# A latent attention layer with its 32 turns written out, its context bound two products later, and its context's norm in the kernel's first block

## The chip, the cores and the metric

The kernel runs on one core of a Trainium2 chip. The metric is the device time of one execution in microseconds; the median of three runs is quoted. Five engines work side by side, each through its own queue in order: PE (TensorE, with PEld for its weight loads), DVE (VectorE), ACT (ScalarE), POOL (GpSimd) and SP (SyncE, which here only issues DMAs). They meet at semaphores. PE's results go to eight PSUM banks, which DVE and ACT read and POOL can't.

## The reference, cut to what matters

A stack of four pairs of layers, each a cross attention and a mixture of experts, on x of 4 x 512 rows of 128 and a context of 4 x 77 rows of 128. The change touches the third of the eight stages, the attention "L1" over latents:

```python
q = norm(x; inner) @ Wq                       # 16 heads of 64
k, v = concat(norm(context), norm(x)) @ Wkv   # 77 + 512 keys
q, k = rmsnorm(q) * qn_g, rmsnorm(k) * kn_g
p = softmax(q @ k.T * 64 ** -0.5, masked)
x = x + (p @ v) @ Wout + bout
```

Norms take the mean and the variance over the 128 features. All of it is float32; where the kernel splits a tensor into a high and a low part, it multiplies the parts in a faster format and adds three products.

## The kernel before

`program` runs one block for the constants (`constants`) and then the eight stages, with a barrier between them. `latent_attention` handles 8 pairs of heads times 4 batches as 32 *turns*; turn t is batch b = t % 4 of pair p = t // 4. A pair's two heads lie on the two halves of the partitions.

In a turn there are five *chunks* k: four of 128 token keys, and a fifth of the 77 context keys. For each chunk PE makes `scores` (into two of banks 0 to 3), ACT makes the exponentials (`exps`, into `probT`), POOL adds them up (`add`, four additions of 1024 columns a turn: chunks 0 and 1 together, then 2, 3 and 4), and PE multiplies them with v (`product`). A softmax needs an upper bound of its scores first. `bound` of chunk k is a coarser product of the next turn's q and k into banks 4 and 5, and DVE takes its row maxima (`read_bound`, a TENSOR_REDUCE). After the fifth, the context's, DVE combines them (`top_wide`), PE transposes that (side product MT) and DVE spreads it to `lead` (`take_lead`), which the scores subtract.

Everything else that PE must do for neighbouring turns goes through one bank, number 7, as *side products*, one after the other: KL and Q (k and q of turn t+2), NKL and NQL (their squared norms), V4 (v of turn t+1), SUM (column sums of turn t-1's exponentials), Y (turn t-1's output), MT, and for the next pair KC (b = 0), NKC (b = 1), VC (b = 2). PE starts one only when DVE or ACT has read the one before it. POOL splits the keys (`part_keys`: `k_high`, `k_low`) and in turns with b = 2 the context's keys (`part_context`); DVE scales and splits the queries (`part_queries`: `q_hat`, `q_high`, `q_low`).

The order is written out by hand, for eight turns, and a hardware loop runs these eight turns four times; every wait then counts from a register. The loop has no special first or last turns: turn 0 also does the side products and products of a turn -1, on cleared tiles, and turns 30 and 31 prepare turns 32 and 33, whose results nobody reads. The weights of the pair are copied within SBUF by two DMAs per pair (`move`) so that their address is constant.

Before the loop stands a prologue: context's norm (DVE, PE, ACT) first, then `norm` of x, the split weights on POOL, and the first two turns' side products, one bank each.

Of the kernel before, what the change touches and what calls it, by code (L numbers as in the profile page):

```python
# [23 lines left out]
P = 128  # L24
# [87 lines left out]
def constants(c):  # L112

    nc, d = c.nc, c.dram
    loaded, built = c.sem("loaded"), c.sem("built")
    counts = c.ctx.enter_context(nc.sbuf_tensor("counts", [P, 12], mybir.dt.int32))
    with nc.Block() as block:
        @block.sync
        def _(sp):
            sp.dma_start(c.resid[:], d["x"]).then_inc(loaded, 16)  # L120
            sp.dma_start(c.vecs[:], d["vecs"]).then_inc(loaded, 16)
            sp.dma_start(c.rows[:], d["rows"]).then_inc(loaded, 16)
            sp.dma_start(c.ctxT[:], d["ctxT"]).then_inc(loaded, 16)
            sp.wait_ge(loaded, 64)

        @block.gpsimd
        def _(pool):
# [15 lines left out]
            step(pool.memset(c.pairsum[64:128, 64:128], 1.0))  # L143


class Norm:
# [27 lines left out]
    def vector(self, dve):  # L174
# [32 lines left out]
        for b in range(BATCH if self.split else 0):  # L207
            self.wait(dve, b)
            at = slice(b * SEQ, (b + 1) * SEQ)
            step(dve.tensor_copy(self.high[:, at], c.normT[:, at]))  # L210
            dve.tensor_tensor(self.low[:, at], c.normT[:, at], self.high[:, at], ALU.subtract).then_inc(self.parted, 1)
# [10 lines left out]
    def scalar(self, act):  # L222
        act.wait_ge(self.var_ready, 1)
        act.activation(self.std[:], self.work[:, 1, :], ACT.Sqrt).then_inc(self.std_ready, 1)
        if self.inner_eps is not None:
            act.wait_ge(self.var_ready, 2)
            act.activation(self.std2[:], self.work[:, 2, :], ACT.Sqrt).then_inc(self.std_ready, 1)
        scale = self.rstd if self.inner_eps is None else self.scale
# [866 lines left out]
def latent_attention(c):  # L1095
# [7 lines left out]
    LOOP = 2 * BATCH  # L1103

    KL, Q, NKL, NQL, V4, SUM, Y, MT, KC, NKC, VC = range(11)
    BY_DVE = (KL, Q, Y, MT, KC)
    PROLOGUE = [(KC, 0), (VC, 2), (NKC, 1), (KL, 7), (Q, 6), (NKL, 3), (NQL, 0), (V4, 1), (KL, 2), (Q, 7), (NKL, 6), (NQL, 3), (MT, 7)]
    EXTRA = (KC, NKC, VC, None)
    LOOPED = [kind for j in range(LOOP) for kind in (KL, NKL, Q, SUM, NQL, V4, EXTRA[j % BATCH], Y, MT) if kind is not None]
    STARTS = [sum(9 - (i % BATCH == BATCH - 1) for i in range(j)) for j in range(LOOP + 1)]  # L1110
    AHEAD_EXPS, AHEAD_ADDS, AHEAD_PV = 6, 4, 5

    with ExitStack() as ctx:
        norm = Norm(c, ctx, "L1", inner_eps=1e-5, gain=c.vec("L1_lg"), shift=c.vec("L1_lb"), split=True)
# [19 lines left out]
        top_tok, top_ctx, top_wide = c.sb(ctx, "L1_top_tok", [P, 2, TPB]), c.sb(ctx, "L1_top_ctx", [P, 2, TPB]), c.sb(ctx, "L1_top_wide", [P, P])  # L1134
# [955 lines left out]
```

## Time and profile before

| | us |
|---|---|
| median of three runs | 2204.88 (2204.24 to 2206.1) |
| the profiled execution | 2210.48 |
| its span, first to last instruction | 2208.6 |
| latent attention in it | 409.3 to 1186.9 |
| PE, DVE, ACT, POOL busy, whole span | 87%, 57%, 39%, 31% |
| mean granted TensorE clock | 0.941 of 2.4 GHz |

The profile's page splits the span in slices and gives the costliest groups of instructions. For this change the trace itself is read: its timeline lists instructions of an engine by start and duration, with the idle time in front of each and what ended it.

### The profile page before, as it was taken

What the parts mean: (1) busy time and instruction counts of PE and PEld (TensorE: products, weight loads), DVE (VectorE), ACT (ScalarE), POOL (GpSimd) and SP (SyncE); (2) the same over time, 40 slices, a digit from 0 to 9 for tenths busy, and PEclk for the clock granted to TensorE, in tenths of its full rate; (3) what the DMA queues carried; (4) which work ended last, traced back from release to release, by engine and by line L of the source; (5) the groups of instructions that cost most, each with busy time, mean ns of one, the idle gap of its engine ahead of it and who ended that gap; (6) DMA issues with size and microseconds to landing.
All of it is one profiled execution on the core that took longest, in us unless ns stands there. A gap on an engine that the chain in (4) does not pass through costs nothing. (4 is left out here: it accounts for less than half of the span.)

```text
span 2208.6 us, 35547 instructions
## 1 busy us (share of the span) xinstructions
PE 1911.2 (87%) x12346; PEld 1335.2 (60%) x12346; DVE 1267.7 (57%) x2588; ACT 853.2 (39%) x1278; POOL 678.6 (31%) x458
## 2 busy tenths in 40 slices
PE   4978999479989989998996999959869999969798
PEld 2547999334444444444443788835546789947697
DVE  4755111556656565655665544459779975547533
ACT  2553434245545544554554222225510030045443
POOL 3321110335555564655563011033321222012110
PEclk9997999779999999999998899979979999979899
DMA  1000000100000000000000000000010000000000
GB/s 35 1 15 7 28 19 10 35 0 8 8 2 8 8 2 8 1 8 9 1 3 20 11 19 19 10 17 1 1 30 19 24 29 15 0 20 0 15 20 29
DMA packets 19844, 28.54 MB, mean 13 GB/s; under 512 B 3356, under 2 KB 13497, under 8 KB 19462
## 3 DMA queue, kind: packets, MB, share of 16 engines
q1 hardware_dynamic: 19718, 26.86, 3.9%
q8 instruction: 79, 1.29, 0.2%
q14 instruction: 47, 0.39, 0.1%
HBM read 23.71 MB, written 1.05 MB: 11 GB/s over the span
## 5 line engine op out<-in xcount | busy, mean ns | idle before, releaser
L1253 POOL TENSOR_TENSOR sb_L_total<-sb_L_total,sb_L_probT 128x1024 f32<-128x1024 f32 (+1 forms) x96 | 227.5, 2370 | 127.1 <-ACT sb_L_probT L1527 64.7
L1619 DVE TENSOR_REDUCE sb_L_top_tok<-banks 128x2 f32<-128x1024 f32 x132 | 161.8, 1226 | 81.2 <-PE banks L1339 81.1
L1525 ACT ACTIVATE sb_L_probT<-banks 128x1024 f32<-128x1024 f32 x128 | 130.0, 1015 | 120.1 <-PE banks L1370 112.3
L350 POOL TENSOR_TENSOR sb_L_prob<-sb_L_prob,sb_L_rsum 128x616 f32<-128x616 f32 (+1 forms) x96 | 98.1, 1045 | 227.0 <-DVE sb_L_rsum L566 227.0
L1380 PE MATMUL banks<-sb_L_probT,sb_L_v 128*64 128x512 f32 x520 | 138.2, 611 | 0.0
L1919 DVE SCALAR_TENSOR_TENSOR sb_L2f_hid<-banks,sb_L2f_weight,sb_L2f_hid 128x512 f32<-128x512 f32 x192 | 134.7, 744 | 3.2 <-PE banks L88 1.9
L1018 ACT ACTIVATE sb_L0f_hidden<-banks,sb_L0f_b 128x512 f32<-128x512 f32 x128 | 87.8, 689 | 112.8 <-PE banks L88 111.5
L1046 DVE SCALAR_TENSOR_TENSOR sb_resid<-banks,sb_L0f_weight,sb_resid 128x128 f32<-128x128 f32 x128 | 36.1, 344 | 164.5 <-PE banks L966 163.9
L1249 POOL TENSOR_TENSOR sb_L_total<-sb_L_probT 128x1024 f32<-128x1024 f32 x32 | 76.2, 2380 | 163.7 <-ACT sb_L_probT L1525 163.7
L966 PEld LDWEIGHTS banks<-sb_L0f_w,sb_L0f_hidden 128*128 128x128 f32 x1024 | 119.7, 192 | 2.8
L492 ACT ACTIVATE sb_L_probT<-banks 77x512 f32<-77x512 f32 x160 | 89.9, 590 | 80.7 <-PE banks L402 80.7
L1015 ACT ACTIVATE sb_L1f_gate<-banks 112x512 f32<-112x512 f32 x96 | 57.4, 598 | 162.5 <-PE banks L88 162.5
L966 PE MATMUL banks<-sb_L0f_w,sb_L0f_hidden 128*128 128x128 f32 x1024 | 119.8, 275 | 0.0
L1991 DVE SCALAR_TENSOR_TENSOR sb_resid<-banks,sb_L2f_weight,sb_resid 128x128 f32<-128x128 f32 x192 | 67.4, 351 | 69.2 <-PE banks L88 50.5
L388 PE MATMUL banks<-sb_L_kdiag,sb_L_qT 128*128 (+2 forms) x192 | 85.2, 586 | 17.2 <-DVE sb_L_prob L557 9.0
L966 PEld LDWEIGHTS banks<-sb_L1f_w,sb_L1f_hidden 112*128 112x128 f32 x768 | 92.1, 195 | 7.5 <-DVEq L1076 4.4
L966 PE MATMUL banks<-sb_L1f_w,sb_L1f_hidden 112*128 112x128 f32 x768 | 92.5, 278 | 3.9 <-DVEq L1076 3.9
L1060 DVE TENSOR_TENSOR sb_L1f_hidden<-sb_L1f_gate,banks 112x512 f32<-112x512 f32 x96 | 65.8, 687 | 49.5 <-PE banks L88 47.1
L402 PE MATMUL banks<-sb_ident,sb_L_prob 128*77 128x128 f32 x640 | 93.1, 280 | 0.0
L86 PE MATMUL banks<-sb_L2f_w_high,sb_L2f_norm_low 128*128 128x512 f32 x192 | 81.6, 425 | 9.8 <-DVE sb_L2f_hid L1919 9.6
L86 PE MATMUL banks<-sb_L2f_w_high,sb_L2f_hidT_low 128*128 128x384 f32 x256 | 86.3, 337 | 1.7 <-DVEq L1982 1.7
L88 PE MATMUL banks<-sb_L2f_w_high,sb_L2f_hidT_high 128*128 128x384 f32 x256 | 86.1, 336 | 0.0
(460 smaller groups left out, 4589.6 us busy)
## 6 DMA issues: line engine op xcount, KB each, us to landing
sb_L2f_w<-L2f_w SPq DMA_DIRECT2D x12, 256.0 KB, 2.6
sb_L2f_w<-L2f_w SPq DMA_DIRECT2D x4, 768.0 KB, 4.3
sb_L1f_w<-L1f_gu SPq DMA_DIRECT2D x8, 336.0 KB, 3.0
sb_L0f_w<-L0f_w SPq DMA_DIRECT2D x8, 259.0 KB, 2.7
sb_L0f_w<-L0f_w SPq DMA_DIRECT2D x8, 256.0 KB, 2.9
sb_L1f_w<-L1f_dn SPq DMA_DIRECT2D x8, 168.0 KB, 2.9
sb_L3f_w<-L3f_w SPq DMA_DIRECT2D x9, 129.0 KB, 2.1
sb_L3f_w<-L3f_w SPq DMA_DIRECT2D x9, 128.0 KB, 2.2
```

The lines of the kernel that those rows point to most:

```text
L86: pe.matmul(out, sl, mh, start=start, stop=False)
L88: return pe.matmul(out, sh, mh, start=False, stop=stop)
L350: pool.tensor_tensor(grid, grid, bcast(rsum[:, i % PROBS, half], [None, KEYS]), ALU.mult).then_inc(normed, 1)
L402: last = pe.transpose(ps[0:KEYS, TURN + g % 2, a * P:(a + 1) * P], prob[:, i, h * KEYS:(h + 1) * KEYS], c.ident[:])
L492: act.activation(probT[:, g * GROUP:(g + 1) * GROUP, :].rearrange("k h t -> k (h t)"), ps[0:KEYS, TURN + g % 2, :], ACT.Copy).then_inc(tur ...
L966: last = pe.matmul(ps[:, YBANK + b % 2, t * P:(t + 1) * P], hid[:, b % 2, f, t * P:(t + 1) * P], w2[:, u, f, :], start=(f == 0), stop=(f = ...
L1018: act.activation(hid[:, b % 2, f, :], ps[0:R, slot, :], func, bias=bias).then_inc(hid_ready, 1)
L1253: pool.tensor_tensor(sums[rows], sums[rows], probT[rows, k], ALU.add).then_inc(added, 1)
L1380: last = pe.matmul(O[HEAD[h]], v[:, w, k, HEAD[h]], probT[:, k, h, :], start=(k == 0), stop=False)
L1525: act.activation(probT[:, k], ps[:, slot:slot + 2, :], ACT.Exp).then_inc(exped, 1)
L1619: ins = dve.tensor_reduce(top_tok[:, :, k:k + 1].rearrange("p h k -> p (h k)"), ps[:, 4:6, :], AX.X, ALU.max)
L1919: dve.scalar_tensor_tensor(out=hid[:, n, :], in0=ps[:, n % BANKS, :], scalar=flat[:, bass.ds(n * L + e, 1)], in1=hid[:, n, :], op0=ALU.mul ...
```

## The change

Three things at once.

1. The loop over four times eight turns becomes Python code for 32 turns, on every engine. Waits count constants. The work for turns -1, 32 and 33 is gone; all eight pairs' weights stay in SBUF (split once), so the copies by DMA are gone too, and the loads of all weights are issued at the start of the stage.
2. The bound of the context chunk moves behind V4, product 0 and, where there is one, the pair's side product; on DVE its read moves behind `part_queries`. The context's raw keys are taken from the bank by ACT instead of DVE.
3. What depends on the context and the masks alone (`LatentContext`: norm, transposes, masks, constants) moves into the kernel's first block. In the stage's prologue x's norm now comes first; its parts 2 and 3 are split last on DVE, the remaining seven pairs' weights are split on POOL behind `part_keys` of turn 1, and the first bounds alternate between banks 4, 5 and banks 0, 1. The exponentials' table is loaded in the middle of x's norm.

```diff
 def constants(c, early):
...
+            sp.dma_start(c.vecs[:], d["vecs"]).then_inc(vecs_in, 16)
+            made.sync(sp)
             sp.dma_start(c.resid[:], d["x"]).then_inc(loaded, 16)
-            sp.dma_start(c.vecs[:], d["vecs"]).then_inc(loaded, 16)
...
             def _(pool):
...
-                pool.wait_ge(w_in, 32)
-                step(pool.tensor_tensor(now_high[:, 0], w_all[:, 0, 0:2], one, ALU.mult))
-                pool.tensor_tensor(now_low[:, 0], w_all[:, 0, 0:2], now_high[:, 0], ALU.subtract).then_inc(w_parted, 1)
-                more = bcast(one, [PAIRS, None, None])
-                step(pool.tensor_tensor(w_high[:, 1:], w_all[:, 1:, 0:2], more, ALU.mult))
-                pool.tensor_tensor(w_low[:, 1:], w_all[:, 1:, 0:2], w_high[:, 1:], ALU.subtract).then_inc(w_parted, 1)
...
+                pool.wait_ge(first_in, 16)
+                part_weights(0, 1)
+                part_context(0)
+                part_keys(0)
+                pool.wait_ge(w_in, 16)
+                part_keys(1)
+                part_weights(1, PAIRS)
                 pool.tensor_tensor(c.resid[:], c.resid[:], bcast(c.row("L1_bout"), [TILES, None]), ALU.add).then_inc(bias_added, 1)
...
             def _(pe):
...
-                with pe.Fori(0, TURNS // LOOP) as g:
-                    for j in range(LOOP):
...
+                pe.wait_ge(w_parted, 1)
+                use_side(KC, 0)
+                pe.wait_ge(out_in, 32)
+                use_side(VC, 0)
+                norm.tensor(pe)
...
+                for turn in range(TURNS):
...
+                    scores(turn, 3)
+                    if more:
+                        bound(turn + 1, 3)
+                        use_side(V4, turn + 1)
+                    product(turn, 0)
+                    if p + 1 < PAIRS and b < BATCH - 1:
+                        use_side((KC, NKC, VC)[b], p + 1)
+                    if more:
+                        bound(turn + 1, 4)
+                    scores(turn, 4)
+                    if turn > 0:
+                        use_side(Y, turn - 1)
+                    product(turn, 1)
+                    if more:
+                        use_side(MT, turn + 1)
...
             def _(dve):
...
+                for turn in range(TURNS):
...
+                    if more:
+                        read_bound(turn + 1, 3)
+                    if turn % BATCH == 2 and turn // BATCH + 1 < PAIRS:
+                        scale_context(turn // BATCH + 1)
+                    if much:
+                        part_queries(turn + 2)
+                    if more:
+                        read_bound(turn + 1, 4)
+                    if turn > 0:
+                        add_result(turn - 1)
+                    if more:
+                        take_lead(turn + 1)
```

DVE, in a turn with b = 1, from the read of the fourth token bound on. Before (the REGISTER_ALU rows compute the loop's wait values):

```order
L1619 TENSOR_REDUCE sb_L_top_tok<-banks 128x2
L1617 REGISTER_ALU
L1622 TENSOR_REDUCE sb_L_top_ctx<-banks 128x8
L1625 TENSOR_TENSOR sb_L_top_wide<-sb_L_top_tok,sb_L_top_ctx 128x2x4
L1657 REGISTER_ALU
L1659 SCALAR_TENSOR_TENSOR sb_L_q_hat<-sb_L_q_inv,sb_L_q_raw 128x512
L100 REGISTER_ALU
L1660 CAST sb_L_q_high<-sb_L_q_hat 128x512
L100 REGISTER_ALU
L1661 TENSOR_TENSOR sb_L_q_low<-sb_L_q_hat,sb_L_q_high 128x512
L1669 REGISTER_ALU
L1671 TENSOR_TENSOR sb_resid<-banks,sb_resid 128x512
```

Now:

```order
L1633 TENSOR_REDUCE sb_L_top_tok<-banks 128x2
L1668 SCALAR_TENSOR_TENSOR sb_L_q_hat<-sb_L_q_inv,sb_L_q_raw 128x512
L1669 CAST sb_L_q_high<-sb_L_q_hat 128x512
L1670 TENSOR_TENSOR sb_L_q_low<-sb_L_q_hat,sb_L_q_high 128x512
L1635 TENSOR_REDUCE sb_L_top_ctx<-banks 128x8
L1637 TENSOR_TENSOR sb_L_top_wide<-sb_L_top_tok,sb_L_top_ctx 128x2x4
L1681 TENSOR_TENSOR sb_resid<-banks,sb_resid 128x512
L1641 TENSOR_TENSOR sb_L_lead<-banks,sb_L_negblock 128x512
```

The three instructions of `part_queries` stood behind `top_wide` and stand ahead of the context's read and of `top_wide` now.

PE, in a turn with b = 1, from the fourth token bound to the context's scores (`sb_L_kc_sq` is NKC, `sb_L_wv,sb_normT` V4, `sb_L_probT,sb_L_v` product 0). Before:

```order
L1339 MATMUL banks<-sb_L_k_high,sb_L_q_high 128x512 x2
L1336 REGISTER_ALU
L1342 MATMUL banks<-sb_L_barred,sb_L_ones 128x312 x2
L1346 MATMUL banks<-sb_L_kc_high,sb_L_q_high 128x78 x8
L1425 REGISTER_ALU
L1307 MATMUL banks<-sb_L_wv,sb_normT 64x128 x8
L1380 MATMUL banks<-sb_L_probT,sb_L_v 64x512 x2
L1430 REGISTER_ALU
L1322 REGISTER_ALU
L1286 MATMUL banks<-sb_L_kc_sq,sb_pairsum 64x308 x2
L1352 REGISTER_ALU
L1362 MATMUL banks<-sb_L_q_high,sb_L_kc_low 77x512 x2
```

Now:

```order
L1390 MATMUL banks<-sb_L_k_high,sb_L_q_high 128x512 x2
L1358 MATMUL banks<-sb_L_wv,sb_normT 64x128 x8
L1431 MATMUL banks<-sb_L_probT,sb_L_v 64x512 x2
L1334 MATMUL banks<-sb_L_kc_sq,sb_pairsum 64x308 x2
L1394 MATMUL banks<-sb_L_barred,sb_L_ones 128x312 x2
L1398 MATMUL banks<-sb_L_kc_high,sb_L_q_high 128x78 x8
L1413 MATMUL banks<-sb_L_q_high,sb_L_kc_low 77x512 x2
```

The context's bound (L1342 and L1346, now L1394 and L1398) followed the fourth token bound at once and now has two or three products ahead of it.

POOL, in the new prologue, from the first turns' keys to the first addition of turn 0:

```order
L1288 TENSOR_TENSOR sb_L_k_high<-sb_L_k_raw,sb_one 128x512
L1289 TENSOR_TENSOR sb_L_k_low<-sb_L_k_raw,sb_L_k_high 128x512
L1282 TENSOR_TENSOR sb_L_w_high<-sb_L_w_all,sb_one 128x1792
L1283 TENSOR_TENSOR sb_L_w_low<-sb_L_w_all,sb_L_w_high 128x1792
L1316 TENSOR_TENSOR sb_resid<-sb_resid,sb_rows 128x2048
L1303 TENSOR_TENSOR sb_L_total<-sb_L_probT 128x1024
```

The two weight splits (L1282, L1283) stood ahead of all keys before.

## Rows read from the trace of the kernel before

**Rows 1.** The page: its head.

```profile
span 2208.6 us, 35547 instructions
```

**Rows 2.** Timeline of DVE: `lead`, five times (start us, us; idle before in brackets).

```profile
605.30 0.69 DVE L1629 TENSOR_TENSOR sb_L_lead<-banks,sb_L_negblock 128x512 fp32r<-128x512 f32 x1 [0.42 <-PE banks L1318]
627.52 0.69 DVE L1629 TENSOR_TENSOR sb_L_lead<-banks,sb_L_negblock 128x512 fp32r<-128x512 f32 x1 [0.42 <-PE banks L1318]
648.21 0.69 DVE L1629 TENSOR_TENSOR sb_L_lead<-banks,sb_L_negblock 128x512 fp32r<-128x512 f32 x1 [0.42 <-PE banks L1318]
676.08 0.69 DVE L1629 TENSOR_TENSOR sb_L_lead<-banks,sb_L_negblock 128x512 fp32r<-128x512 f32 x1 [0.42 <-PE banks L1318]
697.42 0.69 DVE L1629 TENSOR_TENSOR sb_L_lead<-banks,sb_L_negblock 128x512 fp32r<-128x512 f32 x1 [0.42 <-PE banks L1318]
```

**Rows 3.** PE's waits in the loop, 475 to 1185 us (us in total, times, longest).

```profile
PE banks L1342 <- DVE sb_L_top_tok L1619: 42.4, 32, 1.3
```

**Rows 4.** Timeline of PE: end of turn 7, b = 3, and the loop's jump.

```profile
640.55 0.40 PE L1339 MATMUL banks<-sb_L_k_high,sb_L_q_high 64*128 64x512 f32 x2
642.27 0.42 PE L1342 MATMUL banks<-sb_L_barred,sb_L_ones 64*128 64x312 f32 x2 [1.32 <-DVE sb_L_top_tok L1619]
...
642.99 1.09 PE L1307 MATMUL banks<-sb_L_wv,sb_normT 128*64 128x128 f32 x16
...
645.95 1.09 PE L1315 MATMUL banks<-sb_L_wo,sb_L_mixedT 128*64 128x128 f32 x16
...
647.84 0.33 PE L1318 MATMUL banks<-sb_ident,sb_L_top_wide 128*128 128x128 f32 x1
...
653.00 0.79 PE L1362 MATMUL banks<-sb_L_q_high,sb_L_k_low 64*128 64x512 f32 x2 [4.83 <-issue]
```

**Rows 5.** Timeline of DVE and POOL over the same stretch.

```profile
641.73 1.27 POOL L1235 TENSOR_TENSOR sb_L_k_low<-sb_L_k_raw,sb_L_k_high 128x512 fp32r<-128x512 f32 x1
642.96 2.39 POOL L1253 TENSOR_TENSOR sb_L_total<-sb_L_total,sb_L_probT 128x1024 f32<-128x1024 f32 x1
...
640.99 1.23 DVE L1619 TENSOR_REDUCE sb_L_top_tok<-banks 128x2 f32<-128x1024 f32 x1 [0.45 <-PE banks L1339]
...
643.94 1.43 DVE L1625 TENSOR_TENSOR sb_L_top_wide<-sb_L_top_tok,sb_L_top_ctx 128x8 f32<-128x8 f32 x1
...
647.09 0.69 DVE L1671 TENSOR_TENSOR sb_resid<-banks,sb_resid 128x512 f32<-128x512 f32 x1
```

**Rows 6.** Timeline of POOL and DVE in turn 6, b = 2, beside `part_context`.

```profile
625.10 0.85 POOL L1242 TENSOR_TENSOR sb_L_kc_low<-sb_L_kc_raw,sb_L_kc_high 128x308 fp32r<-128x308 f32 x1
...
625.34 1.16 DVE L1661 TENSOR_TENSOR sb_L_q_low<-sb_L_q_hat,sb_L_q_high 128x512 fp32r<-128x512 f32 x1
```

**Rows 7.** Stretches by engine (start:end, us, busy and count; PEclk, DMA share, GB/s).

```profile
542.00:648.00 106.00, 97.52 (x660) 47.69 (x658) 66.37 (x77) 55.33 (x74) 60.41 (x33) 1.00 0.02 5
...
1183.20:1185.00 1.80, 0.00 (x0) 0.02 (x1) 0.69 (x1) 0.91 (x2) 0.00 (x0) 1.00 0.00 0
1185.00:1187.00 2.00, 1.14 (x16) 0.86 (x16) 0.69 (x1) 0.00 (x0) 0.00 (x0) 0.73 0.00 0
```

**Rows 8.** Timeline of the stage's prologue, all engines.

```profile
409.28 0.33 SPq L1172 DMA_DIRECT2D sb_L_cx<-ctx  x1
...
418.63 3.60 POOL L1229 TENSOR_TENSOR sb_L_w_high<-sb_L_w_all,sb_one 128x2048 fp32r<-128x2048 f32 x1
...
429.72 3.18 DVE L177 BATCH_NORM_STATS2 sb_L_stats<-sb_resid 128x6 f32<-128x128 f32 x16
...
466.08 4.51 POOL L1258 TENSOR_TENSOR sb_resid<-sb_resid,sb_rows 128x2048 f32<-128x2048 f32 x1
...
473.11 0.17 DVE L1625 TENSOR_TENSOR sb_L_top_wide<-sb_L_top_tok,sb_L_top_ctx 128x8 f32<-128x8 f32 x1
...
475.71 0.79 PE L1362 MATMUL banks<-sb_L_q_high,sb_L_k_low 64*128 64x512 f32 x2
```

**Rows 9.** Timeline: the first instruction of the first stage's ACT queue.

```profile
7.69 1.28 ACT L469 ACT_TABLE_LOAD   x1 [7.69 <-PEq L117]
```

More of the change, by code:

```diff
@@ L206, in vector, with part @@
             last.then_inc(self.staged[0], 1)
[L207 to L211, printed above, removed]
+        self.step = step
+        for b in range(parts if self.split else 0):
+            self.part(dve, b)
+    def part(self, dve, b):
+        self.wait(dve, b)
+        at = slice(b * SEQ, (b + 1) * SEQ)
+        self.step(dve.tensor_copy(self.high[:, at], self.c.normT[:, at]))
+        dve.tensor_tensor(self.low[:, at], self.c.normT[:, at], self.high[:, at], ALU.subtract).then_inc(self.parted, 1)
     def tensor(self, pe):
@@ L1328, in use_side, with bound @@
                     last.then_inc(side_done, 1)
-                def bound(turn, b, u, k, first=False):
+                def bound(turn, k, banks=4):
+                    p, b = turn // BATCH, turn % BATCH
                     if k == 0:
@@ L1334, in bound @@
                         pe.wait_ge(q_ready, turn + 1)
-                    if not (first and k == 0):
-                        pe.wait_ge(bound_read, turn * CHUNKS + k)
+                    if banks == 4 and turn + k > 0:
+                        pe.wait_ge(bound_read, turn * CHUNKS + k - (turn == 0))
                     if k < TPB:
                         for h in range(2):
-                            last = pe.matmul(ps[:, 4 + h, :], q_high[HEAD[h], b, k * P:(k + 1) * P], k_high[HEAD[h], b, :], start=True, stop=True)
+                            last = pe.matmul(ps[:, banks + h, :], q_high[HEAD[h], b, k * P:(k + 1) * P], k_high[HEAD[h], b, :], start=True, stop=True)
@@ L1509, in take_v @@
[L1509 to L1517 removed]
+                norm.scalar(act, "natural_log_exp_and_others")
@@ L1579, in _ @@
+                    exps(turn, 4)
+                invert_sum(TURNS - 1)
             @block.vector
             def _(dve):
[L1581 to L1587 removed]
@@ L1714, in _ @@
-                end = use_of(TURNS // LOOP, 0, KL)
+                scale_keys(0)
+                take_keys(1)
+                part_queries(0)
+                take_queries(1)
+                scale_keys(1)
+                read_bound(0, 0)
+                read_bound(0, 1, 0)
+                read_bound(0, 2)
+                read_bound(0, 3, 0)
+                read_bound(0, 4)
+                take_lead(0)
+                part_queries(1)
+                norm.part(dve, 2)
+                norm.part(dve, 3)
```

802 lines of the change are left out of this document (382 added, 420 removed).

## The prediction

> **What bounds the kernel now.** I read the page's head first [rows 1]: a span of 2208.6 us, of which latent attention takes 409.3 to 1186.9. Inside its loop the view by stretches shows PE busy 97.5 of 106 us at full clock, while DVE, POOL and ACT have 66, 60 and 55 [rows 7]. So PE sets the pace, and PE's waits are the gains to be had. Two stand out: 32 times 1.3 us ahead of the context's bound, for DVE's read of the bound before it [rows 3], and 4.83 us of "issue" ahead of the first scores behind turn 7 [rows 4]. That is the loop's jump, of which there are three between four passes. The distance between `lead` instructions gives the turns: 22.2 us for b = 2, 20.7 for b = 3, 27.9 over the jump, and 21.3 for the turn behind [rows 2]. Last, the prologue: x's norm begins 20.4 us after the stage's first DMA [rows 8], because DVE does the context's norm first and is held up behind POOL.
>
> The point on which this case turns is in the DVE and POOL rows. `top_wide`, a combination of 8 columns, takes 0.17 us in the prologue, where POOL is idle (its addition of the bias has ended at 470.59) [rows 8]. In the loop it takes 1.43 and ends at 645.37, with POOL's third addition, 645.35 [rows 5]. In turn 6 `q_low` takes 1.16 us, ending 0.55 after POOL's `kc_low` at 625.95 [rows 6]. So such DVE instructions, all inputs in SBUF, wait until a running POOL instruction ends; the reads of PSUM (1.23) don't.
>
> **The change, step by step.** Times are counted from the start of DVE's fourth read, T = 640.99 in [rows 4, 5]; MT, which opens PE's next turn, starts at T+6.85 there.
>
> *The jumps.* A jump turn is 27.87 - 21.34 = 6.53 us longer than a plain one [rows 2]: 4.83 idle [rows 4], the rest PE at low clock. Three: **-19.6**. Other straight code inside the loop shows no such gap, so I let all of it go.
>
> *The context's bound.* The wait on PE goes: V4 and product 0 cover the 1.23 us read. By itself that is 31 times 1.32 = 41 us. But DVE's `part_queries` moves ahead of the context's read, into the time when POOL works. Now POOL's `k_low` runs T+0.74 to T+2.01 and its third addition follows at once [rows 5]. `q_hat` wants to start at T+1.25 and gets in at T+2.0; by the 0.55 us of [rows 6] it ends at T+2.6. The addition, waiting, goes next; at 2.39 less some 0.15 of dispatch that has passed meanwhile (an estimate) it ends at T+4.8. `q_high` (0.3) ends at T+5.1. On PE, V4, product 0 and the context's scores take 2.96 and the bound 0.72 [rows 4], so with b = 3 the exponentials of the context are ready at about T+4.9, POOL's fourth addition is waiting, and it goes ahead of `q_low`: T+7.3. Then `q_low` 0.55, the context's read 0.8, `top_wide` 0.17, the result's addition 0.69 [rows 5]: MT at T+9.6, 2.7 us later than before. With b = 0 or 1 the side product puts the exponentials 0.6 us later, `q_low` gets in first, but `top_wide` then waits for the fourth addition (T+8.0), and MT comes at T+8.8 instead of T+7.5 (the turn of 21.34 less the 13.9 from MT to T): +1.3. With b = 2 POOL's two context splits interleave too: the same chain with `kc_high` and `kc_low` in it gives T+10.35 against T+8.3 (22.22 less 13.9), +2.05. For b = 3 I mix 9.6 and 8.8 (the order of `q_low` and the addition hangs on 0.1 us) and take +2.5. From one MT to the next T (13.9 us: MT is 0.37 ahead of `lead`, so 627.15 to 640.99) nothing changes. Over turns 1 to 29, 7 x 1.3 + 8 x 1.3 + 7 x 2.05 + 7 x 2.5: **+51.4**. The bounds: -41 if the three instructions were never held, +78 if each of 29 turns lost the 2.7 us of b = 3.
>
> *The clock.* PE would then idle 2.7 us ahead of MT in turns with b = 0 or 1, and about 4 in the others. At gaps of 1.32 the clock stays 1.00; after a gap of some 2 us at the stage's end it falls to 0.73, so a part of those 2 us ran at 1.2 GHz [rows 3, 7]. Behind the jump, 6.53 - 4.83 = 1.7 us are lost beyond the idle time, which I put down to the clock. So a turn pays 0 to 1.7; I take 1.0, since the shorter gaps lie near the smallest that dropped it: **+29** over 29 turns (0 to 49).
>
> *No turn -1, 32, 33.* A product or side product costs PE 0.92 to 0.95 us (Y and product 1 take 1.89 together [rows 4]). Turn 0 loses five of them, but its squared norms still wait for ACT, and MT still comes late: **-2.2**. Turn 30 loses KL, Q, NKL, NQL and all of the hold-up: **-5.5**. Turn 31 loses these four, V4, five bounds (4 x 0.35 + 0.72), the wait of 1.3 and MT: **-8.5**. The error of the three together is 3 us.
>
> *The prologue.* x's norm starts 20.4 us sooner [rows 8]. It then waits some 2.4 us, because PE has VC ahead of the transposes and VC needs 2 MB of weights (an estimate from the 1.5 MB that landed by 416). KL of turn 0 then follows the transposes directly, about 4 us gained, and bounds in two pairs of banks gain 3. Against that: POOL splits seven pairs' weights behind the keys of turn 1, 3.60 x 7/8 twice or a bit more, then adds the bias, 4.51 [rows 8], about 11.7 us in which `top_wide`, `part_queries` and the norm's last two parts, all SBUF to SBUF, are held. The first scores wait for them all. My chain puts these at 409.3 + 46.4 = 455.7 instead of 475.7: **-20.0**, between -25 and -16.
>
> *The first block.* It ends before 7.69 [rows 9], when the last of three loads lands. Four DMAs more stand ahead of x on SP's queue; each costs it 0.33 to 1.1 us. DVE's and PE's context work takes to about the same time: **+2.3**, between +1 and +4. ACT's table load at 7.69 goes, but POOL holds DVE then anyway: 0.
>
> *Free edits.* The copies of weights by DMA go, and nobody waited for them. The context's raw keys go from DVE (0.48) to ACT, which idles there. The table load inside x's norm (1.28) lies under PE's wait for VC; uncovered it would cost 0.7. Register arithmetic between PE's matmuls goes too: no row shows a matmul that waits for it, so 0.
>
> **Sum:** -19.6 + 51.4 + 29 - 2.2 - 5.5 - 8.5 - 20.0 + 2.3 = +26.9. On the profiled execution that is 2210.48 + 26.9 = 2237.4; it lies 5.6 us above the median of 2204.88, so for the median the sum gives 2231.8.
>
> A rule that bears on the jumps: the Trainium skill (Advanced Engine Details and Errata, Control Flow Timing) gives a compare-and-branch about 108 ns. The row shows 4.83 us idle there, so the measurement decides. By the page the jump itself would give back 0.3 us, not 19.6, and the sum would be some 2251.
>
> **The rivals.**
> *No hold-up (faster).* POOL's additions might be what gives way, `part_queries` ends at T+3.1, and MT follows PE at about T+5.4. For it: with the keys' splits DVE and POOL alternate, and a short instruction may slip in between. Against: `top_wide` lost 1.2 us in all 32 turns. It gives -54 (all other terms) - 41 = 2110. It decides from the point where `q_high` needn't wait for the third addition.
> *Hold-up, clock stays.* 2231.8 - 29 = 2203, no change. For it: the gaps are shorter than 4.83. Against: the fall after some 2 us.
> *Hold-up larger.* The fourth addition goes ahead of `q_low` in all turns and each pays the full 1.7: 7 + 8 turns at 0.8 more, 29 at 0.7 more, the splits' 0.8 for b = 3 too: 2232 + 12 + 20 = 2264.
> *The gap isn't the jump's.* If the 4.83 us are the fetching of the program and written-out code meets them too, 14.5 to 19.6 comes back: about 2250. Against: eight turns of straight code between two jumps show none.
>
> **How the numbers follow.** Forecast 0.48, no hold-up 0.20, clock stays 0.15, larger 0.12, fetching 0.05. The time is the forecast's, 2232; its own range is 2212 to 2258. The range for 8 in 10 reaches down into "clock stays" and towards the fast case, whose centre stays outside: 2150 to 2262. A difference of 0.2%, 4.4 us, is about what a measurement can tell here. Slower: forecast, larger, fetching and a third of "clock stays", 0.66; same 0.07; faster 0.27.
>
> **What the new profile would show.** If right: PE's wait of 1.3 ahead of the context's bound gone, and in its place one of 2 to 4 us ahead of MT for DVE; `q_high` near 2.5 us long in every turn, ending with POOL's third addition; `top_wide` or `q_low` ending with the fourth; clock slices in the stage below 1.0; turns of 23 to 25 us; no gap near 5 us; first scores near 458 (the first block's 2.3 included). Wrong: `q_high` at 0.43 and turns of 20 us; or turns of 23 with the clock at 1.00.

## The result and the profile after

| | before | after |
|---|---|---|
| median, us (four runs each, side by side) | 2205.49 | 2265.61 |
| the profiled execution | 2210.48 | 2265.53 |
| its span | 2208.6 | 2263.5 |
| latent attention in it, up to the next stage's first instruction | 409.3 to 1188.1 | 412.7 to 1240.8 |
| mean granted TensorE clock | 0.941 | 0.917 |

The ratio is 1.0272, with a 95% interval of 1.0255 to 1.029: the changed kernel is 60 us slower, and the forecast was 27 us slower, with a range that ended at 2262.

The page's head has 2300 instructions fewer than in [rows 1]:

```profile
span 2263.5 us, 33239 instructions
```

PE's waits in the stage, 480 to 1240 us (total, times, longest):

```profile
PE banks L1369 <- DVE sb_resid L1681: 93.8, 29, 3.9
PE banks L1334 <- DVE sb_L_q_raw L1651: 5.4, 29, 0.2
```

L1369 is MT. The 32 waits of 1.3 us in [rows 3] are gone, and 29 of 3.2 us on average stand at the end of the turns. What MT waits for is `add_result` (L1681), the last DVE instruction ahead of `take_lead`; behind whom that one queued is seen in the turn with b = 3. DVE and POOL, with PE's rows of the context's bound and of MT, against [rows 4, 5]:

```profile
844.51 1.23 DVE L1633 TENSOR_REDUCE sb_L_top_tok<-banks 128x2 f32<-128x1024 f32 x1 [0.55 <-PE banks L1390]
845.16 1.27 POOL L1289 TENSOR_TENSOR sb_L_k_low<-sb_L_k_raw,sb_L_k_high 128x512 fp32r<-128x512 f32 x1
845.65 1.33 DVE L1668 SCALAR_TENSOR_TENSOR sb_L_q_hat<-sb_L_q_inv,sb_L_q_raw 128x512 f32<-128x512 f32 x1
846.28 0.41 PE L1394 MATMUL banks<-sb_L_barred,sb_L_ones 64*128 64x312 f32 x2
846.39 5.31 POOL L1307 TENSOR_TENSOR sb_L_total<-sb_L_total,sb_L_probT 128x1024 f32<-128x1024 f32 x2
...
847.01 2.49 DVE L1669 CAST sb_L_q_high<-sb_L_q_hat 128x512 fp32r<-128x512 f32 x1
849.54 2.71 DVE L1670 TENSOR_TENSOR sb_L_q_low<-sb_L_q_hat,sb_L_q_high 128x512 fp32r<-128x512 f32 x1
852.17 0.80 DVE L1635 TENSOR_REDUCE sb_L_top_ctx<-banks 128x8 f32<-128x624 f32 x1
853.00 0.17 DVE L1637 TENSOR_TENSOR sb_L_top_wide<-sb_L_top_tok,sb_L_top_ctx 128x8 f32<-128x8 f32 x1
853.09 0.68 DVE L1681 TENSOR_TENSOR sb_resid<-banks,sb_resid 128x512 f32<-128x512 f32 x1
853.83 0.33 PE L1369 MATMUL banks<-sb_ident,sb_L_top_wide 128*128 128x128 f32 x1 [3.91 <-DVE sb_resid L1681]
```

T is 844.51. `q_hat` ends at 846.98, 0.55 us behind `k_low`; `q_high` takes 2.49 and `q_low` 2.71, where in the run adds_wait below, with POOL out of the way, they take 0.43 and 0.69. The POOL row holds the third and fourth addition together; `q_low` ends 0.55 us behind the second of them (851.70). DVE's instructions that read a PSUM bank keep their lengths with POOL at work: the reads their 1.23 (here) and 0.80 (turns with b = 0 and 1), `add_result` its 0.68 (the kernel before, adds_wait).

DVE's `lead` rows, five turns' starts, b = 3, 0, 1, 2 between them:

```profile
828.65 0.69 DVE L1641 TENSOR_TENSOR sb_L_lead<-banks,sb_L_negblock 128x512 fp32r<-128x512 f32 x1 [0.57 <-PE banks L1369]
854.19 0.69 DVE L1641 TENSOR_TENSOR sb_L_lead<-banks,sb_L_negblock 128x512 fp32r<-128x512 f32 x1 [0.42 <-PE banks L1369]
878.19 0.69 DVE L1641 TENSOR_TENSOR sb_L_lead<-banks,sb_L_negblock 128x512 fp32r<-128x512 f32 x1 [0.42 <-PE banks L1369]
902.16 0.69 DVE L1641 TENSOR_TENSOR sb_L_lead<-banks,sb_L_negblock 128x512 fp32r<-128x512 f32 x1 [0.42 <-PE banks L1369]
927.63 0.69 DVE L1641 TENSOR_TENSOR sb_L_lead<-banks,sb_L_negblock 128x512 fp32r<-128x512 f32 x1 [0.57 <-PE banks L1369]
```

The turns take 25.54, 24.00, 23.97 and 25.47 us; in the trace before, turns with these b and without a jump mostly took 20.7, 21.4, 21.3 and 21.9 (the b = 2 of [rows 2], 22.2, is the longest of its kind), and none now has a gap of 4.83. The stretches by engine (start:end, us, busy and count of PE, PEld, DVE, ACT, POOL; granted clock, DMA share, GB/s), for the answer to [rows 7]:

```profile
485.00:828.00 343.00, 294.02 (x1852) 143.39 (x1848) 222.61 (x213) 157.43 (x214) 180.71 (x92) 0.92 0.00 1
828.00:854.00 26.00, 21.60 (x130) 10.51 (x130) 16.27 (x16) 10.67 (x14) 12.18 (x6) 0.89 0.00 1
854.00:878.00 24.00, 21.05 (x133) 10.18 (x132) 15.45 (x15) 11.56 (x16) 12.39 (x6) 0.93 0.00 1
```

The clock was 1.00 in the loop and is 0.89 to 0.93. MT to T, the stretch of a turn in which nothing was to change (13.9 us), is 15.4 with b = 0 (853.83 to 869.22).

The prologue's end, against [rows 8], and the first instruction behind the first block, against [rows 9]:

```profile
447.07 0.17 DVE L1637 TENSOR_TENSOR sb_L_top_wide<-sb_L_top_tok,sb_L_top_ctx 128x8 f32<-128x8 f32 x1
...
448.47 3.18 DVE L1668 SCALAR_TENSOR_TENSOR sb_L_q_hat<-sb_L_q_inv,sb_L_q_raw 128x512 f32<-128x512 f32 x1
451.06 4.94 POOL L1316 TENSOR_TENSOR sb_resid<-sb_resid,sb_rows 128x2048 f32<-128x2048 f32 x1
451.68 4.60 DVE L1669 CAST sb_L_q_high<-sb_L_q_hat 128x512 fp32r<-128x512 f32 x1
...
459.19 0.79 PE L1413 MATMUL banks<-sb_L_q_high,sb_L_k_low 64*128 64x512 f32 x2 [11.36 <-DVE sb_L_norm_low L235]
...
10.92 0.15 DVE L551 TENSOR_SCALAR sb_L_bq<-sb_vecs 128x1 f32<-128x1 f32 x1 [0.86 <-PEq L118]
```

### The profile page after: what moved, and what is told of

It reads as the page before. It is cut to its first block and busy times, and to the rows that moved or that the text cites. A ratio compares the mean times of both kernels' runs of the same rounds, so it can differ in the third digit from the quotient of the medians.

```text
span 2263.5 us, 33239 instructions
## 1 busy us (share of the span) xinstructions
PE 1931.8 (85%) x12232; PEld 1346.7 (59%) x12232; DVE 1326.6 (59%) x2557; ACT 844.1 (37%) x1266; POOL 681.7 (30%) x447
## 5 line engine op out<-in xcount | busy, mean ns | idle before, releaser
L1307 POOL TENSOR_TENSOR sb_L_total<-sb_L_total,sb_L_probT 128x1024 f32<-128x1024 f32 (+1 forms) x96 | 244.8, 2550 | 70.7 <-ACT sb_L_probT L1582 59.1
L1633 DVE TENSOR_REDUCE sb_L_top_tok<-banks 128x2 f32<-128x1024 f32 x128 | 156.5, 1224 | 92.5 <-PE banks L1390 92.5
L1431 PE MATMUL banks<-sb_L_probT,sb_L_v 128*64 128x512 f32 x512 | 155.1, 687 | 0.2 <-DVE sb_L_mixedT L1675 0.2
L1369 PE MATMUL banks<-sb_ident,sb_L_top_wide 128*128 128x128 f32 x32 | 11.8, 367 | 99.3 <-DVE sb_resid L1681 93.8
L428 PEld LDWEIGHTS banks<-sb_ident,sb_L_prob 128*77 128x77 f32 x640 | 76.1, 154 | 20.7 <-issue 18.4
```

The source lines that it names most:

```text
L428: last = pe.transpose(ps[0:KEYS, TURN + g % 2, a * P:(a + 1) * P], prob[:, i, h * KEYS:(h + 1) * KEYS], c.ident[:])
L1307: pool.tensor_tensor(sums[rows], sums[rows], probT[rows, k], ALU.add).then_inc(added, 1)
L1431: last = pe.matmul(O[HEAD[h]], v[:, turn % 2, k, HEAD[h]], probT[:, k, h, :], start=(k == 0), stop=False)
L1633: dve.tensor_reduce(top_tok[:, :, k:k + 1].rearrange("p h k -> p (h k)"), ps[:, banks:banks + 2, :], AX.X, ALU.max).then_inc(bound_read, 1)
```

## The experiments

Eleven kernels. Times are medians, ratios are against runs of the kernel before on the same chip. "Turns" are `lead` to `lead` in the profiled execution, for b = 0, 1, 2, 3; the clock is that of nearly all turns behind the first. The runs fell on several chips, on which the kernel before took 2205.49, 2206.15 (both_back, dve_back, move_alone, adds_cut), 2208.28 (adds_wait, fourth_waits, filled, prologue) and 2209.38 (loop_wait, adds_half, best): where kernels of different groups are compared in us, some 3 us are the group's.

| kernel | us | ratio (95%) | turns, us | clock, stage |
|---|---|---|---|---|
| before | 2205.49 | | 21.4, 21.3, 21.9, 20.7 | 0.99 |
| after | 2265.61 | 1.0272 (1.0255 to 1.029) | 24.0, 24.0, 25.5, 25.5 | 0.91 |
| both_back | 2163.96 | 0.9805 (0.9756 to 0.9854) | 21.4, 21.4, 21.9, 20.8 | 1.00 |
| dve_back | 2241.26 | 1.0148 (1.0096 to 1.0201) | 22.8 to 25.4, mean 24.1 | 0.93 |
| move_alone | 2322.06 | 1.0512 (1.0462 to 1.0562) | 24.2 or 25.2, 24.0, 25.5, 24.5 to 25.8 | 0.90 |
| adds_cut | 2114.42 | 0.9566 (0.9519 to 0.9614) | 19.9, 19.9, 20.5, 19.3 | 1.00 |
| adds_wait | 2117.13 | 0.9594 (0.9578 to 0.961) | 19.9, 19.9, 20.3, 19.3 | 1.00 |
| fourth_waits | 2158.85 | 0.978 (0.9763 to 0.9796) | 20.7, 20.7, 22.3, 20.7 or 22.1 | 0.99 |
| filled | 2222.55 | 1.0058 (1.004 to 1.0077) | 22.6, 22.6, 24.0, 23.3 | 1.00 |
| prologue | 2260.73 | 1.0239 (1.0222 to 1.0256) | 23.9, 23.9, 25.3, 25.9 | 0.91 |
| loop_wait | 2162.5 | 0.9787 (0.9751 to 0.9824) | 20.2, 19.8, 20.2, 19.2 | 0.99 |
| adds_half | 2152.89 | one run | 21.3, 21.2, 21.8, 20.7 | 1.00 |
| best | 2106.78 | 0.9543 (0.9514 to 0.9572) | 19.9, 19.9, 20.3, 19.3 | 1.00 |

**both_back.** On PE:

```diff
                         bound(turn + 1, 3)
+                        bound(turn + 1, 4)
                         use_side(V4, turn + 1)
...
-                    if more:
-                        bound(turn + 1, 4)
                     scores(turn, 4)
```

and on DVE, as in the next kernel:

```diff
+                    if more:
+                        read_bound(turn + 1, 4)
...
                         part_queries(turn + 2)
-                    if more:
-                        read_bound(turn + 1, 4)
```

> The changed kernel with the orders of before inside a turn: the context's bound directly behind the fourth token bound on PE, part_queries behind its read and top_wide on DVE. What is left of the change is the written-out code, the shorter first and last turns, the new prologue and the first block. My theory (the moved order is the whole loss, the written-out code meets no gap of its own): turns of before without the jump, 21.3, 21.3, 22.2, 20.7 us, the 1.3 us wait ahead of the context's bound back, granted clock near 1.00; 2205.5 - 19.6 (jumps) - 16.5 (prologue and first block as measured) - about 8 (turns 30 and 31) = 2161, between 2154 and 2172. Rival 'the gap is fetching of the program, and written-out code meets it too': gaps near 5 us somewhere, 2176 to 2185. Rival 'long code slows the turns by itself': turns of 23 to 25 us, above 2230.

2163.96, 3 us from the expected 2161. The wait ahead of the context's bound is back (42.1 us in 31 times), the long turns are gone, and no gap near 5 us is left. So the written-out code with its prologue and its first block gains 42 us, and the whole loss sits in the move of the context's bound and its read. (ACT still takes the context's raw keys here.)

**dve_back.** DVE's order alone put back.

> The changed kernel with only DVE's order put back: part_queries behind read_bound(turn + 1, 4) and top_wide. PE keeps the new order. My theory: top_wide is then held by at most POOL's third addition, to about T + 4.5, and MT follows at PE's own pace (T + 6.1 with b = 0 or 1, T + 5.5 with b = 3). Neither the wait of 1.3 us nor the one ahead of MT is left: turns of 20.0, 20.0, 20.8, 19.4 us, clock 1.00. Turns 1 to 30 then take 597 us instead of 736: 2265.6 - 139 = 2126, between 2115 and 2138. Rival 'PE's order is the loss' (the context's scores stand behind the bound, so exponentials and everything behind them come later): turns of 24 us stay, 2250 or more. Rival 'the stall moves on': q_low comes so late behind the fourth addition that the next turn's first bound waits for it by 1 to 2 us, 2155 to 2190.

2241.26: a miss by 115 us, and the rival "the stall moves on" was right in kind but far too small. DVE, POOL and PE's MT in a turn with b = 0:

```profile
763.63 0.81 DVE L1635 TENSOR_REDUCE sb_L_top_ctx<-banks 128x8 f32<-128x624 f32 x1 [2.00 <-PE banks L1398]
764.47 0.23 DVE L1637 TENSOR_TENSOR sb_L_top_wide<-sb_L_top_tok,sb_L_top_ctx 128x8 f32<-128x8 f32 x1
764.62 0.68 DVE L1668 SCALAR_TENSOR_TENSOR sb_L_q_hat<-sb_L_q_inv,sb_L_q_raw 128x512 f32<-128x512 f32 x1
765.34 0.43 DVE L1669 CAST sb_L_q_high<-sb_L_q_hat 128x512 fp32r<-128x512 f32 x1
...
765.76 2.34 POOL L1307 TENSOR_TENSOR sb_L_total<-sb_L_total,sb_L_probT 77x1024 f32<-77x1024 f32 x1 [1.08 <-ACT sb_L_probT L1584]
765.80 2.85 DVE L1670 TENSOR_TENSOR sb_L_q_low<-sb_L_q_hat,sb_L_q_high 128x512 fp32r<-128x512 f32 x1
768.57 0.68 DVE L1681 TENSOR_TENSOR sb_resid<-banks,sb_resid 128x512 f32<-128x512 f32 x1
769.30 0.33 PE L1369 MATMUL banks<-sb_ident,sb_L_top_wide 128*128 128x128 f32 x1 [2.89 <-DVE sb_resid L1681]
```

`top_wide` is early now, but the fourth addition starts 0.04 us ahead of `q_low`, holds it for its whole length, and `add_result` stands behind `q_low` in DVE's queue. I had asked whether the bound waits for `q_low`, and not who is queued behind it.

**fourth_waits.** dve_back, and on POOL:

```diff
+                    if turn + 2 < TURNS:
+                        pool.wait_ge(q_ready, turn + 3)
                     add(turn, 4)
```

> The kernel with DVE's old order (part_queries behind the context's read) and PE's new one, 2241 us, with one wait more on POOL: the fourth addition starts only when q_low is written. My theory of that kernel: the context's bound now comes so late that q_low runs into the fourth addition (2.85 us instead of 0.55), and add_result is queued behind q_low, and MT on PE waits for add_result. With the fourth addition kept behind, q_low takes 0.55, MT comes 2.2 us earlier in turns with b = 0, 1 and 2 and nearly as much with b = 3, and the clock comes back to 1.00 (1.0 to 1.5 us a turn): turns of 20.3 to 21.2, 2241 - 29 x 3.5 = 2140, between 2128 and 2158. Rival 'MT waits for something else, q_low is long since it has time': 2230 or more.

2158.85, 0.85 above the range. `q_low` is down to 0.69 in plain turns; MT still waits 34.5 us in 29 times, since `part_queries` is ahead of `add_result`, and in turns with b = 2 the context's splits take turns with it.

**move_alone.** The kernel before with the two moves, in its loop:

```diff
-                        bound_next(4)
                         beside(V4, 1)
...
+                        bound_next(4)
                         scores(turn, j, b, u, w, 4)
...
-                        read_bound(turn + 1, 4, base)
...
+                        read_bound(turn + 1, 4, base)
                         add_result(at(Y), (b - 1) % BATCH)
```

> The kernel before, loop and prologue untouched, with the two moves alone: the context's bound behind V4, product 0 and the pair's side product on PE, its read behind part_queries on DVE. My theory: the turns lengthen as in the changed kernel, by 2.7, 2.7, 3.3 and 4.9 us (b = 0 to 3), the three jumps stay. 31 turns by a mean of 3.35 is +104: 2309, between 2298 and 2320. Rival 'the long turns come in part from written-out code': the move alone costs less, 2240 to 2290. Rival 'the prologue's misfit makes the changed kernel late': near 2205.

2322.06, 2 us above the range. The turns are those of the changed kernel, and the three jump turns take 29.6 to 30.0. The move costs about as much in the loop as in written-out code: 116 us here, 102 there (2265.61 - 2163.96), and in turns 1 to 29 alone 98 and 100.

**adds_cut.** POOL's third and fourth additions nearly gone (the sums leave out most of chunks 3 and 4):

```diff
-                        pool.tensor_tensor(sums[rows], sums[rows], probT[rows, k], ALU.add).then_inc(added, 1)
+                        cols = slice(0, SEQ if k == 2 else 16)
+                        pool.tensor_tensor(sums[rows, :, cols], sums[rows, :, cols], probT[rows, k, :, cols], ALU.add).then_inc(added, 1)
```

> The changed kernel in which POOL's additions of chunks 2 is whole, and those of chunks 3 and 4 cover only 16 of 512 columns per head (the sums leave the rest of these two chunks out). All orders stay as in the changed kernel. My theory (DVE's instructions from SBUF to SBUF are held while a POOL instruction runs): q_hat still waits for k_low, but q_high takes about 0.43 instead of 2.49 and q_low 0.55 instead of 2.71; DVE is through with part_queries at T + 3.5, the context's read and top_wide by T + 4.6, MT goes at PE's pace, turns of 20.0, 20.0, 20.8, 19.4 us, clock 1.00: 2126, between 2115 and 2140. Rival 'the order on DVE costs by itself, whatever POOL does': q_high stays at 2.5 and turns at 24 us, 2260.

2114.42, 0.6 below the range. The order of the change is kept, and with the two additions out of the way its turns are shorter than before by 1.4 us each: what the move was worth.

**adds_half.** The same with `SEQ // 2` in place of 16.

> The changed kernel with POOL's additions of chunks 3 and 4 cut to 256 of 512 columns per head (the sums leave the rest out), 1.2 us each instead of 2.4. My theory (a DVE instruction from SBUF to SBUF is held until the running POOL instruction ends, and the two take turns): q_high still ends 0.2 to 0.4 us behind the third addition, so it is 1.2 to 1.4 us long instead of 2.49; part_queries is through at T + 4.0, and MT follows at PE's pace: 2115 to 2128. Rival 'DVE is slowed by a share as long as POOL works, not held': q_high ends ahead of the addition's end, near 0.9 us. Rival 'the hold has a length of its own': q_high stays at 2.5.

A turn with b = 0:

```profile
811.19 1.27 POOL L1289 TENSOR_TENSOR sb_L_k_low<-sb_L_k_raw,sb_L_k_high 128x512 fp32r<-128x512 f32 x1
811.68 1.33 DVE L1669 SCALAR_TENSOR_TENSOR sb_L_q_hat<-sb_L_q_inv,sb_L_q_raw 128x512 f32<-128x512 f32 x1
812.42 1.72 POOL L1308 TENSOR_TENSOR sb_L_total<-sb_L_total,sb_L_probT 128x512 f32<-128x512 f32 x1
...
813.04 1.39 DVE L1670 CAST sb_L_q_high<-sb_L_q_hat 128x512 fp32r<-128x512 f32 x1
814.47 0.69 DVE L1671 TENSOR_TENSOR sb_L_q_low<-sb_L_q_hat,sb_L_q_high 128x512 fp32r<-128x512 f32 x1
...
815.90 1.26 POOL L1308 TENSOR_TENSOR sb_L_total<-sb_L_total,sb_L_probT 77x512 f32<-77x512 f32 x1 [1.75 <-ACT sb_L_probT L1585]
815.91 1.27 DVE L1638 TENSOR_TENSOR sb_L_top_wide<-sb_L_top_tok,sb_L_top_ctx 128x8 f32<-128x8 f32 x1
```

The halved addition itself waits for `q_hat` first (until 813.01). `q_high` is 1.39 and ends 0.29 behind it, as expected of a hold until the end; so the hold has the length of POOL's instruction. The time, 2152.9, is a miss (2115 to 2128 expected): `top_wide`, of 8 columns, meets the start of the other halved addition and takes 1.27 instead of 0.17. That I had left out. A rule bears on this: the Trainium skill (SBUF — State Buffer, Who interferes with whom) says that DVE and GpSimd share a pair of ports as an exclusive lock, held for the whole instruction, and that the loser is blocked, not slowed by a share. The trace agrees in 1.39, 2.49 and 1.27.

**adds_wait.** The changed kernel, all work kept, and on POOL:

```diff
+                    if turn + 1 < TURNS:
+                        pool.wait_ge(top_ready, turn + 2)
                     add(turn, 3)
```

> The changed kernel with one wait more, on POOL: the third addition of a turn starts only when top_wide of the next turn is written. All work and all other orders stay. My theory (it is POOL's long additions that get in between DVE's instructions from SBUF to SBUF): with the additions behind them, part_queries, the context's read and top_wide are through at T + 4.6, as in the run with the short additions; the additions end by T + 9.5, long before anybody needs them. Turns of 19.9, 19.9, 20.5, 19.3 us, clock 1.00, no wait ahead of MT: 2115, between 2106 and 2128. Rival 'the short additions gained because there was less work on POOL and ACT, not because nothing got in between': 2200 or more. Rival 'additions that late hold the sums of the next turn or DVE's scaling of the keys': turns of 21 to 22, 2150 to 2180.

2117.13. A turn with b = 3:

```profile
770.52 1.28 POOL L1289 TENSOR_TENSOR sb_L_k_low<-sb_L_k_raw,sb_L_k_high 128x512 fp32r<-128x512 f32 x1
771.01 1.34 DVE L1670 SCALAR_TENSOR_TENSOR sb_L_q_hat<-sb_L_q_inv,sb_L_q_raw 128x512 f32<-128x512 f32 x1
772.38 0.43 DVE L1671 CAST sb_L_q_high<-sb_L_q_hat 128x512 fp32r<-128x512 f32 x1
772.84 0.69 DVE L1672 TENSOR_TENSOR sb_L_q_low<-sb_L_q_hat,sb_L_q_high 128x512 fp32r<-128x512 f32 x1
...
774.28 0.17 DVE L1639 TENSOR_TENSOR sb_L_top_wide<-sb_L_top_tok,sb_L_top_ctx 128x8 f32<-128x8 f32 x1
...
774.53 2.38 POOL L1307 TENSOR_TENSOR sb_L_total<-sb_L_total,sb_L_probT 128x1024 f32<-128x1024 f32 x1 [2.73 <-DVE sb_L_top_wide L1639]
```

One wait on an engine that has slack takes 148 us from the changed kernel. It moves POOL's addition by 2.7 us, and no wait of PE on POOL appears in the turns.

**loop_wait.** move_alone with the same wait, in the loop:

```diff
+                        pool.wait_ge(top_ready, turn + 2)
                         add(turn, w, 3)
```

> The kernel before with its loop and prologue, with the two moves (2322 us) and the wait on POOL ahead of the third addition. My theory: the moves then give what they give in written-out code, 1.5 us a turn (21.4 to 19.9, 21.9 to 20.3, 20.8 to 19.3); the jumps stay at 6 to 7 us each: 2206 - 31 x 1.5 = 2160, between 2150 and 2172; turns of 19.9, 19.9, 20.4, 19.3 us. Rival 'in the loop the move gains nothing even then' (the context's raw keys are read by DVE there, ahead of part_queries): 2195 or more.

2162.5. The move gains in the loop too, once the additions keep off. The three jump turns (b = 0) take 26.8, 25.1 and 25.1 us, where a plain one takes 20.2.

**filled.** To part the idle time from the clock: useless matmuls in the wait.

```diff
+                        if 0 < turn < TURNS - 2:
+                            n = (turn + 1) * CHUNKS
+                            pe.wait_ge(exped, n - 1)
+                            for i in range(FILLERS):
+                                h = i % 2
+                                pe.matmul(ps[:, n % 2 * 2 + h, :], q_high[HEAD[h], b, 0:P], k_high[HEAD[h], b, :], start=True, stop=True)
                         use_side(MT, turn + 1)
```

> The changed kernel with 20 matmuls more on PE ahead of MT in turns 1 to 29 (2.3 us at full clock, into the banks that the next scores overwrite; nobody reads the results). They fill most of PE's wait for DVE and move nothing that DVE waits for. My theory (1.5 us of each long turn is PE at low clock behind the idle time): the granted clock of the stage goes to nearly 1.00, MT to T takes 13.9 us again, turns of 22.5 to 24.0: 2265.6 - 29 x 1.5 = 2222, between 2212 and 2240. Rival 'the turn's end hangs on DVE and POOL alone, PE's clock costs nothing': 2266 within 4. Rival 'the added work costs, or the clock falls all the same': above 2275.

2222.55. The row from 485 to 1150 us, nearly all of turns 1 to 29, columns as above:

```profile
485.00:1150.00 665.00, 633.66 (x4384) 325.86 (x4384) 458.48 (x436) 324.76 (x438) 369.49 (x187) 1.00 0.00 1
```

`q_high` is still 2.5 and MT is still held back to the end of `add_result`, but the clock is 1.00, and 43 us are gone from the median, 45 from turns 1 to 29. So the late MT and the clock are two costs.

**prologue.** POOL's splits of weights and the bias spread over later turns (PE's and DVE's waits for them go along and aren't shown):

```diff
-                part_weights(1, PAIRS)
-                pool.tensor_tensor(c.resid[:], c.resid[:], bcast(c.row("L1_bout"), [TILES, None]), ALU.add).then_inc(bias_added, 1)
+                part_weights(1, 2)
...
                     add(turn, 4)
+                    if turn < BATCH:
+                        x = c.resid[:, turn * TPB:(turn + 1) * TPB, :]
+                        pool.tensor_tensor(x, x, bcast(c.row("L1_bout"), [TPB, None]), ALU.add).then_inc(bias_added, 1)
+                    if turn % BATCH == 3 and turn // BATCH + 2 < PAIRS:
+                        part_weights(turn // BATCH + 2, turn // BATCH + 3)
```

> The changed kernel with POOL's prologue lightened: only pair 1's weights are split ahead of turn 0, the others one pair at a time at the end of turns with b = 3, and the bias is added in four parts at the end of turns 0 to 3. The turns' orders are those of the changed kernel. My theory (q_high, 4.60 us, and the parts of x's norm behind it are held by POOL's split and bias, and PE's first scores wait 11.4 us for them): q_high near 0.43, first scores 7 us sooner: 2258.5, between 2253 and 2263. Rival 'the first scores wait for something else as well' (bounds, lead): a gain under 3 us.

2260.73, 4.9 us less than the changed kernel by the medians, 7 by the two ratios. The first scores start at 449.62 instead of 459.19, 9.6 us sooner, and the last `lead` 9.1 us sooner. The span is only 4.5 us shorter: from the last `lead` to the end of the kernel, where nothing differs, this execution took 1049.6 us and the changed kernel's 1045.0. Over the profiled executions of all kernels with written-out turns that stretch lies between 1041 and 1050, so a gain of a few us is better read inside a stage than from the end.

**best.** adds_wait and prologue together, and on PE:

```diff
+                    if kind == KL and of in (2, 3):
+                        norm.wait_parts(pe, of)
...
-                norm.wait_parts(pe)
```

> The changed kernel with the wait on POOL ahead of the third addition (2117.1), the lightened prologue on POOL (9.4 us earlier into turn 1 by its profile, 4.9 by its times), and PE no longer waiting ahead of turn 0 for the last parts of x's norm, which only the keys of turns 2 and 3 need. My theory: the gains add up, since they lie in different places; first scores near 446 instead of 449.6, but DVE is busy with the parts until 449.5, so of these 4 us some 2.5 remain: 2117.1 - 7 - 2.5 = 2107.5, between 2101 and 2113. Rival 'the prologue's gain is lost again in turn 0, where POOL has the bias and more weights to do': 2117 within 3.

2106.78, 4.6% below the kernel before: the gains add up, and turn 0 doesn't give back what the prologue gained.

## Why the prediction was wrong

The direction and the mechanism were right; the size was not: 60 us instead of 27. Here the forecast's terms stand against the two profiled executions. "Hold-up" is turns 1 to 29 of filled (674.7 us) less those of before without the jumps (637.9 - 19.2); "clock" is turns 1 to 29 of after (719.6) less those of filled.

| term | forecast | measured |
|---|---|---|
| first block | +2.3 | +3.4 |
| prologue, to the first scores | -20.0 | -20.0 |
| turn 0 | -2.2 | 0.0 |
| three jumps | -19.6 | -19.2 |
| hold-up by `part_queries` | +51.4 | +55.9 |
| clock | +29 | +45.0 |
| turn 30 | -5.5 | -5.2 |
| turn 31 | -8.5 | -7.3 |
| the stages behind | 0 | +2.2 |
| sum | +26.9 | +54.9 |

*The step that failed* is the term for the clock: "So a turn pays 0 to 1.7; I take 1.0, since the shorter gaps lie near the smallest that dropped it". The turns pay 1.4, 1.4, 1.5 and 2.2 (b = 0 to 3), all near my upper end or above it: 16 of the 28 us by which the sum is short. The 1.7 came from one jump, taken as the most that a turn could lose. The two other jumps of the same trace idle for less and lose more:

```profile
830.10 0.79 PE L1362 MATMUL banks<-sb_L_q_high,sb_L_k_low 64*128 64x512 f32 x2 [4.77 <-issue]
1006.10 0.80 PE L1362 MATMUL banks<-sb_L_q_high,sb_L_k_low 64*128 64x512 f32 x2 [3.46 <-issue]
```

Their turns take 28.00 and 27.33 us where a plain one takes 21.37, so 1.9 and 2.5 us are lost beyond the idle time. With the first one's 1.7 that is 2.0 on average: the price was on view in the kernel before, and the bound of 1.7 came from the cheapest of three.

Scaling it down for "shorter gaps" had nothing behind it either. A gap ahead of MT is paid for in the turn that MT opens. The 3.9 us that end turns with b = 3 cost the next turn (b = 0) 1.4; the 2.6 that end turns with b = 0 and 1 cost 1.4 and 1.5; the 3.5 that end turns with b = 2 cost 2.2. PE's MT at the end of a turn with b = 0 and of one with b = 2:

```profile
877.82 0.33 PE L1369 MATMUL banks<-sb_ident,sb_L_top_wide 128*128 128x128 f32 x1 [2.58 <-DVE sb_resid L1681]
828.14 0.47 PE L1369 MATMUL banks<-sb_ident,sb_L_top_wide 128*128 128x128 f32 x1 [3.53 <-DVE sb_resid L1681]
```

The second takes 0.47 us, where the first and the one of 853.83 take 0.33: there the clock had fallen before MT began, and it stood at 0.50 up to 833. At the other two it fell only after MT. Why the longer gap of 3.9 ends at full clock and that of 3.5 doesn't, the runs don't show.

*The hold-up* was right in size and in its chain. Per turn filled shows 1.25, 1.3, 2.0 and 2.6 us, against 1.3, 1.3, 2.05 and 2.5. With b = 3, MT came at T + 9.3, between the 9.6 and 8.8 that I had mixed; `q_high` took 2.49 and ended with the third addition, `q_low` with the fourth, as said. Of the 4.5 us more, 2.8 is clock that filling didn't bring back, 1.4 each in turn 1, behind the unfilled wait of turn 0, and in turn 28; the stretches that hold these two turns are at 0.93. Why in turn 28, the runs don't show. Another 1.4 lie in turns 28 and 29: they have no side product for a next pair, take the 23.3 of a turn with b = 3, and lose 0.7 each beyond the 1.3 that I gave them. Most of the rest is b = 3.

*The jumps* gave back what the row of 4.83 said, and the kernel both_back shows that written-out code meets no such gap. So the rival "fetching", by which written-out code would meet it too, falls; what PE waits for behind a jump no run shows. The sum by the 108 ns of the page (Advanced Engine Details and Errata, Control Flow Timing, of the Trainium skill) falls as well.

*The prologue* came out to the tenth, but by luck in part: VC waited longer for its weights (3.5 us instead of 2.4), and `top_wide` slipped in between two of POOL's instructions, where I had it held.

*Turn 0* lost its five products and gained nothing: MT waits 4.3 us for `top_wide` there, so products that go only lengthen the wait. I had written that MT comes late, and still booked 2.2.

*The median.* The forecast took 5.6 us off, because the execution shown lay above its median; that of after lies on its median. This offset is another 5 of the 33 us. Where in the kernel it lies isn't shown; the stages behind, whose length varies by some 8 us between executions, are the likely place.

Of the rivals, "hold-up larger" gave the nearest time, 2264, by its second half only: every turn paid the clock, but the fourth addition did not go ahead of `q_low` with b = 0, 1 and 2. "No hold-up" (2110) is what the move would give if POOL gave way; adds_wait, at 2117, is that case made. The range failed since its upper end was that rival's time less 2, with every term of the likeliest case near its middle. Two slips changed little: the rival's sum leaves out its own third item (7 turns at 0.8, with which it gives 2270), and the chance of slower adds up to 0.70, not 0.66.

## What to carry to other kernels

Before an instruction with all inputs in SBUF is moved forward on VectorE, look at what GpSimd runs in the new place: it costs the rest of that GpSimd instruction, and everything queued behind it pays too. Here the cure was one wait on GpSimd, which had the slack. When a stall is put into a PE that was always busy, look at every gap of that size in the trace for what follows it, and price the clock at its full value, here 1.4 to 2.2 us a turn behind gaps of 2.6 to 3.9 us. Filling the gap measures the two apart.

## What the runs showed of the hardware

- The granted clock against PE's longest gap, once a turn: with 1.3 us (adds_half ahead of MT, both_back ahead of the context's bound) 1.00; with 0.7 to 1.9 (fourth_waits, ahead of MT) 0.99; with 2.6 to 3.9 (after, ahead of MT) 0.89 to 0.93.
- A DVE instruction of 0.17 us takes 1.27 when it meets the start of a POOL instruction of 1.26. How much of DVE's work gets in between two POOL instructions hangs on hundredths of a microsecond: in the turn shown of dve_back `q_low` came 0.04 us too late and took 2.85 instead of 0.69.
- A turn with the loop's jump takes 4.9 to 6.6 us more than the same turn without (loop_wait; before 6.0 to 6.6), and written-out code of 32 turns shows no gap of that kind.
